# Tokens as (image, channel) rows, a convolution on row halves, and other issue orders in an attention and Mamba-2 kernel

**Trace summary.** One profiled execution on the slowest core, in us unless ns is written; L12 is line 12 of the kernel. 1 busy time (PEld: TensorE's weight loads), 2 busy tenths in 40 slices (PEclk: granted clock), 3 DMA queues, 4 the chain that ended last, 5 costly groups with the idle time before them and its releaser, 6 DMA issues.

```text
span 60.9 us, 1013 instructions
## 1 busy us (share of the span) xinstructions
PE 50.4 (83%) x330; PEld 33.5 (55%) x330; DVE 37.6 (62%) x141; ACT 25.2 (41%) x62; POOL 19.5 (32%) x42
## 2 busy tenths in 40 slices
PE   0999699967976969972899999999999999983700
PEld 0226267956945937632386545877477478752500
DVE  0075639869697693899963894660726997371530
ACT  0610650799708073262575313353590363120110
POOL 6900699900044044059500000029922100404000
PEclk9999999999999999999999999999999999999655
DMA  0880000000000000000000000000000000002002
GB/s 0 187 302 0 0 0 0 0 0 0 0 0 11 0 5 0 0 0 0 0 0 0 0 0 0 0 16 0 0 0 0 0 0 0 0 0 86 0 0 86
DMA packets 868, 1.06 MB, mean 17 GB/s; under 512 B 96, under 2 KB 736, under 8 KB 864
## 3 DMA queue, kind: packets, MB, share of 16 engines
q1 hardware_dynamic: 576, 0.53, 3.3%
q10 hardware_dynamic: 288, 0.48, 2.1%
HBM read 0.74 MB, written 0.26 MB: 17 GB/s over the span
## 4 chain that ended last, share of the span: by engine, by line
PE 61%; DVE 15%; issue 8%; ACT 6%; POOL 3%; POOLq 1%; DVEq 0%; ACTq 0%
PE bank L1041 11%; PE bank L854 8%; PE bank L938 5%; PE bank L1026 3%; PE bank L985 3%; PE bank L904 3%; PE bank L1090 3%; PE bank L1006 3%; DVE u L591 2%; PE bank L1083 2%; PE bank L1065 2%; DVE s L680 2%; PE bank L970 2%; PE bank L886 2%; PE bank L1099 2%
## 5 line engine op out<-in xcount | busy, mean ns | idle before, releaser
L282 POOL TENSOR_SCALAR_AFFINE_SELECT am<-a 128x512 f32<-128x512 f32 x8 | 5.3, 694 | 14.0 <-DVE a L672 14.0
L854 PE MATMUL bank<-busy 128*128 128x512 bf16 x20 | 7.3, 480 | 1.9 <-POOL busy L238 1.4
L1041 PE MATMUL bank<-am,after 128*128 128x512 f32 x16 | 8.2, 605 | 0.0
L430 ACT ACTIVATE decay<-bank 128x512 f32<-128x512 f32 x8 | 4.8, 594 | 5.5 <-PE bank L1041 5.5
L297 POOL TENSOR_TENSOR yrs<-yve,minus_half 128x2 f32<-128x2 f32 x4 | 3.2, 799 | 9.7 <-DVE yve L741 9.7
L277 POOL TENSOR_TENSOR lrs<-lve,minus_half 128x2 f32<-128x2 f32 x4 | 2.8, 699 | 8.7 <-DVE lve L583 8.7
L713 DVE TENSOR_TENSOR att<-decay,gm 128x512 f32<-128x512 f32 x8 | 5.1, 683 | 0.7 <-ACT decay L430 0.7
L854 PEld LDWEIGHTS bank<-busy 128*128 128x128 bf16 x20 | 2.2, 119 | 4.7 <-issue 3.0
L938 PE MATMUL bank<-vals,probT 128*128 128x65 f32 x32 | 4.0, 277 | 0.4 <-ACT probT L379 0.3
L938 PEld LDWEIGHTS bank<-vals,probT 128*128 128x128 f32 x32 | 3.7, 191 | 0.9 <-issue 0.5
L374 ACT ACTIVATE prob<-bank,neg_max 128x256 f32<-128x256 f32 x8 | 3.2, 480 | 1.9 <-DVE neg_max L560 1.9
(11 more groups left out here) (143 smaller groups left out, 107.8 us busy)
## 6 DMA issues: line engine op xcount, KB each, us to landing
params_late<-in_late ACTq DMA_DIRECT2D x1, 341.0 KB, 3.7
out<-res SPq DMA_DIRECT2D x2, 128.0 KB, 1.7
params_early<-in_early SPq DMA_DIRECT2D x1, 129.0 KB, 3.5
xc<-in_x ACTq DMA_DIRECT2D x1, 128.0 KB, 2.8
xc<-in_x SPq DMA_DIRECT2D x1, 128.0 KB, 2.6
```

The source lines that it names most:

```text
L282: nc.gpsimd.affine_select(out=am[:, p, k, :, :], in_=a[:, p, k, :].unsqueeze(2).to_broadcast([128, NH, T]), compare_op=ALU.is_ge, fill=0.0 ...
L430: nc.scalar.activation(decay[:, p, k, :, :].rearrange("p h t -> p (h t)"), ps_S[(K * p + k) % len(ps_S)][:, :], ACT.Exp).then_inc(s_decay, 1)
L854: mm(where[:, 0:min(columns, 512)], busy[:, 0:128], busy[:, 0:min(columns, 512)], start=True, stop=True)
L1041: mm(ps_S[(K * p + k) % len(ps_S)][:, :], after[:, :], am[:, p, k, :, :].rearrange("p h t -> p (h t)"), start=True, stop=True).then_inc(s_ ...
```

**Old kernel.**

| what | before |
|---|---|
| median of 2 timed runs | 63.54 us (62.76 to 64.33) |
| profiled execution | 62.71 us, span 60.9 us |
| TensorE busy | 50.4 us, 83% of the span |
| VectorE busy | 37.6 us, 62% |
| ScalarE busy | 25.2 us, 41% |
| GpSimd busy | 19.5 us, 32% |

**Computes.**

```python
x = x + proj(softmax(q @ k) @ v)               # q, k, v from group_norm(x); x: (4, 64, 256)
u = layer_norm(tokens(x)) * norm_g + norm_b    # over 64 channels
z, xBC, dt = split(u @ in_w.T)                 # 64, 128, 4
dt = softplus(dt + dt_bias)
xBC = silu(causal_depthwise_conv4(xBC) + conv_b)
xs, Bm, Cm = split(xBC)                        # 64, 32, 32
A = -exp(A_log)                                # 4 heads of 16 channels
state = state * exp(dt * A) + (dt * xs) Bm     # for each token
y = (state @ Cm + Dp * xs) * silu(z)
out = (y * rsqrt(mean(y * y) + EPS) * rms_w) @ out_w.T
gate = sigmoid(se2(relu(se1(mean_over_tokens(out)))))
return x + out * gate
```

**Modification.** The rows of `u` and `uc` now hold (image, channel), with 256 tokens as columns. The projections to z and dt take both images in one matmul against block weights. The convolution takes each tap and each image by itself, on 64 of the 128 rows, into a bank for each image; its bias comes from a matmul of one row, and the factor 0.5 of the silu is in its weights. Those weights are made by one matmul against diagonal taps. The waits of `attend` on hT and on the weights are dropped, the products and the carried state use 32 rows, the segment sums have two banks instead of three, and all four lists of calls are in another order. The parameters of the second block have 750 columns instead of 682.

```diff
 WARM = {
     ("start", 0): 4096,
     ("group", 0): 2048,
-    ("project_dt", 0): 1024,
-    ("transpose_s", 0): 1024,
-    ("attend", 1): 512,
-    ("chunk_state", 1): 512,
+    ("transpose_u", 0): 512,
+    ("transpose_s", 0): 512,
+    ("transpose_s", 1): 512,
+    ("segment_sums", 0, 0): 512,
     ("segment_sums", 1, 2): 512,
-    ("segment_sums", 1, 3): 512,
 }
...
-        ps_S = [bank[1], bank[2], bank[3]]
+        ps_S = [bank[1], bank[2]]
...
 # ScalarE
             def layer_affine(p):
...
-                nc.scalar.activation(uc[0:C, p, :, TAPS - 1:TAPS - 1 + N],
-                                     ps_uT[0:C, :].rearrange("p (b n) -> p b n", b=BP), ACT.Identity,
-                                     scale=pl[0:C, L_NG:L_NG + 1], bias=pl[0:C, L_NB:L_NB + 1])\
-                    .then_inc(s_uclo, 1)
+                nc.scalar.activation(uc[:, p, LEAD:LEAD + N], ps_uT[:, 0:N], ACT.Identity,
+                                     scale=pl[:, L_NG:L_NG + 1], bias=pl[:, L_NB:L_NB + 1]).then_inc(s_uc, 1)
...
-                nc.scalar.activation(half_t[:, p, :, :].rearrange("p b n -> p (b n)"), cv, ACT.Tanh,
-                                     scale=0.5, bias=half_bias[:, 0:1]).then_inc(s_half_t, 1)
-                nc.scalar.activation(half_v[:, p, :, :].rearrange("p b n -> p (b n)"), cv, ACT.Identity,
-                                     scale=0.5, bias=half_bias[:, 0:1]).then_inc(s_half_v, 1)
+            def conv_tanh(p, b):
+                act.wait_ge(s_conv, BP * p + b + 1)
+                nc.scalar.activation(half_t[:, p, b, :], ps_conv[b][:, 0:N], ACT.Tanh).then_inc(s_half_t, 1)
 # VectorE
-                    nc.vector.tensor_scalar(u[:, p, k, :, :],
-                                            h[:, p, k, :].unsqueeze(1).to_broadcast([128, 2, C]), lmv[:, p, k, 0:1],
+                    nc.vector.tensor_scalar(u[:, p, i, b, :], h[:, p, k, :], lmv[:, p, k, 0:1],
                                             lrs[:, p, b, i:i + 1], ALU.subtract, ALU.mult).then_inc(s_u, 1)
...
+            def conv_silu(p, b):
+
+                dve.wait_ge(s_half_t, BP * p + b + 1)
+                nc.vector.scalar_tensor_tensor(s[:, p, b, :], half_t[:, p, b, :], 1.0, ps_conv[b][:, 0:N],
                                                ALU.add, ALU.mult).then_inc(s_s, 1)
...
             softplus(0, 7)
+            conv_silu(0, 1)
             softplus(0, 8)
+            dt_argument(1)
             softplus(0, 9)
             softplus(0, 10)
...
+            sum_of_squares(1, 1)
+            finish(0)
             rms_scale(1, 0)
-            finish(0)
-            gated(1, 1)
-            sum_of_squares(1, 1)
             rms_scale(1, 1)
             finish(1)
 # TensorE
             def attend(p, b):
-                if b == 0:
+                if p == 0 and b == 0:
                     pe.wait_ge(s_vals, PAIRS)
...
-                    else:
-                        pe.wait_ge(s_hT, p)
...
             def project_dt(p):
...
-                for k in range(K):
-                    i, b = divmod(k, BP)
-                    at = TAPS - 1 + T * i
-                    last = mm(ps_dt[:, NH * k:NH * k + NH], uc[0:C, p, b, at:at + T],
-                              pl[0:C, L_WDT:L_WDT + NH], start=True, stop=True)
+                for i in range(NT):
+                    at = LEAD + T * i
+                    last = mm(ps_dt[:, BP * NH * i:BP * NH * (i + 1)], uc[:, p, at:at + T],
+                              pl[:, L_WDT:L_WDT + BP * NH], start=True, stop=True)
                 last.then_inc(s_dtp, 1)
 
             def project_z(p):
...
+                mm(ps_z[:, N:2 * N], pl[:, L_WZ:L_WZ + 128], uc[:, p, LEAD:LEAD + N],
+                   start=True, stop=True).then_inc(s_zp, 1)
+
+            def conv_bias(p):
...
                 for b in range(BP):
-                    last = mm(ps_z[:, N:2 * N], pl[:, L_WZ + 128 * b:L_WZ + 128 * b + 128],
-                              uc[:, p, b, TAPS - 1:TAPS - 1 + N], start=(b == 0), stop=(b == BP - 1))
-                last.then_inc(s_zp, 1)
+                    mm(ps_conv[b][:, 0:N], pl[0:1, L_CBROW:L_CBROW + 128], half_row[0:1, :],
+                       start=True, stop=False)
 
             def convolve(p):
...
-                for j in range(2):
-                    last = mm(ps_conv[:, :], conv_w[:, j, :], uc[:, p, :, 2 * j:2 * j + N],
-                              start=(j == 0), stop=(j == 1))
-                last.then_inc(s_conv, 1)
+                pe.wait_ge(s_uc, p + 1)
+                for j in range(TAPS):
+                    for b in range(BP):
+                        rows = slice(C * b, C * b + C)
+                        last = mm(ps_conv[b][:, 0:N], conv_w[rows, j, :], uc[rows, p, j:j + N],
+                                  start=False, stop=(j == TAPS - 1))
+                        if j == TAPS - 1:
+                            last.then_inc(s_conv, 1)
...
             transpose_u(0)
+            conv_weights()
+            transpose_h(0)
             project_dt(0)
+            transpose_h(1)
+            conv_bias(0)
+            project_z(0)
             convolve(0)
-            project_z(0)
-            transpose_h(1)
+            transpose_u(1)
+            weights()
+            project_dt(1)
             transpose_s(0)
+            project_z(1)
+            products(0)
             segment_sums(0, 0)
-            transpose_u(1)
-            products(0)
             segment_sums(0, 1)
-            project_dt(1)
+            conv_bias(1)
             segment_sums(0, 2)
-            convolve(1)
             segment_sums(0, 3)
-            project_z(1)
             chunk_state(0)
             chunk_output(0, 0)
             chunk_output(0, 1)
+            convolve(1)
             carried(0)
```

More of the change, by code:

```diff
@@ L16 @@
 OC = C + HID
-UP = N + TAPS
+LEAD = TAPS - 1
+UP = N + LEAD
 EPS = 1e-5
@@ L35 @@
 L_NG, L_NB, L_RMS, L_D, L_CONVB, L_SE2B, L_SE1B = 0, 1, 2, 3, 4, 5, 6
[L36 to L39, removed]
+L_CONVW, L_DTB, L_ALOG, L_INW, L_WZ, L_WDT = 8, 12, 16, 20, 148, 276
+L_OUTW, L_OUTWT, L_SE1T, L_SE2T = 284, 412, 476, 492
+L_PICK, L_CBROW = 620, 622
+L_COLS = 750
 def artanh_coefficients(degree):
@@ L83, in attention_mamba_kernel @@
         mix = sb("mix", [128, 2, 128])
-        conv_in = sb("conv_in", [128, TAPS, C])
-        conv_w = sb("conv_w", [128, 2, 128])
+        tap_diag = sb("tap_diag", [128, TAPS, 128])
+        conv_w = sb("conv_w", [128, TAPS, 128])
+        half_row = sb("half_row", [1, N])
         skip_d = sb("skip_d", [128, BP, NH, BP, HD])
@@ L118, in attention_mamba_kernel @@
         lrs = sb("lrs", [128, PAIRS, BP, NT])
[L119 to L121 removed]
+        u = sb("u", [128, PAIRS, NT, BP, C])
+        uc = sb("uc", [128, PAIRS, UP])
         half_t = sb("half_t", [128, PAIRS, BP, N])
@@ L175, in attention_mamba_kernel @@
         ps_y = [bank[5], bank[7]]
-        ps_hT = bank[5]
+        ps_tapped = bank[1]
+        ps_excited = bank[2]
+        ps_hT = [bank[4], bank[5]]
         ps_uT = bank[6]
-        ps_conv = bank[7]
+        ps_conv = [bank[7], bank[3]]
         ps_dt = bank[0]
@@ L269, in _ @@
                                     pattern=[[1, 128]], channel_multiplier=-1).then_inc(s_masks, 1)
-            nc.gpsimd.memset(cs[:, :, :, :], 0.0).then_inc(s_pad, 1)
+            nc.gpsimd.memset(half_row[:, :], 0.5).then_inc(s_row, 1)
+            pool.wait_ge(s_late, 16)
+            pool.wait_ge(s_ident, 1)
+            nc.gpsimd.tensor_tensor(
+                tap_diag[:, :, :], ident[:, :].unsqueeze(1).to_broadcast([128, TAPS, 128]),
+                pl[:, L_CONVW:L_CONVW + TAPS].unsqueeze(2).to_broadcast([128, TAPS, 128]), ALU.mult)\
+                .then_inc(s_taps, 1)
+            for b in range(BP):
+                nc.gpsimd.tensor_tensor(
+                    skip_d[:, b, :, b, :], ident[:, 0:C].rearrange("p (h d) -> p h d", h=NH),
+                    pl[:, L_D:L_D + 1].unsqueeze(2).to_broadcast([128, NH, HD]), ALU.mult).then_inc(s_diag, 1)
             nc.gpsimd.memset(state[:, :, :, :, :, :], 0.0).then_inc(s_pad, 1)
@@ L306, in _ @@
             masked_decay(0, 2)
+            wide_decay(0)
             masked_decay(0, 3)
-            wide_decay(0)
             masked_decay(1, 0)
@@ L311, in _ @@
             masked_decay(1, 2)
+            wide_decay(1)
+            rms_rstd(0, 0)
             masked_decay(1, 3)
-            rms_rstd(0, 0)
-            wide_decay(1)
             rms_rstd(0, 1)
@@ L383, in h_copy, with conv_weights @@
                 act.wait_ge(s_hTp, p + 1)
-                nc.scalar.activation(hT[:, p, :], ps_hT[:, 0:N], ACT.Copy).then_inc(s_hT, 1)
+                nc.scalar.activation(hT[:, p, :], ps_hT[p][:, 0:N], ACT.Copy).then_inc(s_hT, 1)
+            def conv_weights():
+                act.wait_ge(s_wconvp, 1)
+                nc.scalar.activation(conv_w[:, :, :].rearrange("p k c -> p (k c)"), ps_tapped[:, :], ACT.Copy,
+                                     scale=0.5).then_inc(s_wconv, 1)
```

(219 more changed lines are left out.)

75 lines of the change are left out of this document (23 added, 52 removed).

**Outcome.** The kernel now needs 4.6% less time.

| what | before | after |
|---|---|---|
| median | 63.86 us (62.71 to 64.73) | 61.02 us (59.49 to 62.02) |
| ratio | 1 | 0.9539, 95% interval 0.9459 to 0.9618 |
| ratio, second measurement | 1 | 0.9486, 95% interval 0.9389 to 0.9583 |
| profiled execution shown here | 62.71 us, span 60.9 us | 59.93 us, span 58.2 us |
| TensorE busy, first attention to last output projection | 37.43 of 40.76 us | 37.16 of 38.33 us |

The changed kernel is faster by about 5%.

What follows compares the result with a forecast made beforehand. The prediction took TensorE to bound the kernel where the change acts, from 30.20 to 44.50 us. Its terms, -1.4 - 1.25 - 1.2 + 0.6 = -3.25 us, gave 60.3 us, range 58.2 to 62.9.

Steps and rivals of the forecast that it cites:

- the wait on hT: Ahead of the full stretch: pair 1's attention no longer waits for the copy of hT, worth about 1.0 us.
- pair 1 behind that: In pair 1: fewer waits and fewer warming matmuls, put at 1.2 us saved.
- +0.6 at the end: At the kernel's end: finish(0) now stands ahead of pair 1's last scaling, costing 0.6 us.
- The step that failed: Pair 1's transposes, dt and z move ahead of the first segment sum, halved, taking 2.5 us off the full stretch.
- the 1.4 forecast: Net saving on TensorE's full stretch: 2.5 us of pieces leave, about 1.1 us of convolution comes back.
- a shorter affine step and dt: Ahead of the full stretch: the 0.77 us affine step shrinks by about 0.35 us, dt by another 0.5.
- pair 1's dt argument: On VectorE, it now sits inside pair 0's softplus chain, which gives about 0.6 us back.
- The row halves of the convolution: In the convolution: eight 256-column matmuls on 64 rows each overlap, taking 2.0 us against 1.72.
- the rival of a convolution in series: Convolution's row halves run one after another, 3.4 us a pair; with softplus delay about 64.9 us; no separate chance given.
- The rival of a softplus chain that delays every segment sum: Softplus chain, broken up by calls waiting for pair 1, delays every sum; with serial convolution about 64.9 us; no separate chance.
- The bias matmuls: In the convolution: two bias matmuls of 256 columns cost what z costs, 0.86 us.

**Why the prediction was right, and where its sum was not.**

**The main cause.** The kernel became faster because pair 1's attention starts 2.29 us earlier (16.81 instead of 19.10 us), by the order of the calls in the attention part and the dropped wait on hT, the transposed copy of pair 0's attention result. The kernel before with this part alone, in its old row layout and its old order behind, took 0.960 of its time (0.9479 to 0.9721), most of the way to the changed kernel's 0.9486 (0.9389 to 0.9583). The changed kernel with this part undone took 62.13 us where the changed kernel took 59.93 and the kernel before 62.71.

**Two halves of it.** In the kernel before, TensorE computed both pairs' scores, then the transposes of x and the values, and ScalarE copied the values behind them; pair 0's transposes of the probabilities came at 13.15 us, after the second copy. In the changed kernel the transposes of x run while TensorE would wait for the normalised input, and each pair's values are computed ahead of its scores; those transposes begin at 12.07 and pair 0's attention at 13.44 instead of 14.59, 1.15 us earlier. With the attention part alone put into the kernel before it began at 13.31. The other half lies between the two attentions, 4.51 us before and 3.37 after, and is the wait on hT: with the wait put back alone, pair 1's attention began 1.04 us later, 0.97 counted from pair 0's. For the last 0.17 us no run stands alone; a warming matmul of 0.38 us ahead of pair 1's attention fell away too.

**The time was right, in part by luck.** 60.3 us was forecast, in a range of 58.2 to 62.9, and 61.02 was measured. The sum was -3.25 us; the span of the two profiled executions fell by 2.70. Put beside the stages, the forecast had -1.0 for the wait on hT, -1.65 from pair 0's u transposes to pair 1's first segment sum, -1.2 for pair 1 behind that, and +0.6 at the end. Measured were -1.08, +0.37, -1.72 and +0.88, and -1.15 ahead of attention, for which the forecast had nothing.

**The step that failed.** The prediction let pair 1's u transposes, dt and z go from between pair 0's segment sums into the stretch ahead of them, "where TensorE still waits", and took them as free there. From pair 0's first segment sum to pair 1's, the kernel did become 1.54 us shorter (13.57 to 12.03), near the 1.4 forecast, though not by the pieces listed alone: the products (0.89 us) left this stretch as well, and pair 1's s transposes (0.60) came into it. But the stretch ahead, forecast to shrink by 0.25 us (a shorter affine step and dt, less what pair 1's dt argument gives back), grew by 1.91. TensorE had been idle there for 2.04 of 7.89 us, and the change put 3.36 us more work into it: besides pair 1's pieces the products (1.08), pair 0's bias (1.06) and the new weight matmul (0.86), none of which the sum had charged to it. With pair 1's pieces alone put back between the sums, the kernel took 0.9511 of before (0.9405 to 0.9616) instead of 0.9486, a difference inside the noise, and its last output projection ended 0.48 us later; on the chain, moving them is worth no more than that.

**The step that was missing.** The sum had no term for the order of the first projections, scores and values, though the diff showed it; it was worth 1.15 us. By chance this made up for more than half of the 2.02 us by which the part from pair 0's u transposes to pair 1's first segment sum missed its forecast.

**Terms that held.** The wait on hT was put at 1.0 us and measured 0.97 to 1.04. The row halves of the convolution overlap: eight 64-row matmuls took 1.98 and 1.93 us, 2.0 forecast; one after another, at the 0.43 us of a z matmul with as many columns, they would take 3.4 us by estimate. That rules out the rival of a convolution in series. The Trainium skill's page "TensorEngine Tiling (Array Packing)", section "Theoretical Speedup", states up to twofold for a dimension of at most 64; the trace shows 3.4 / 1.98, or 1.7. The rival of a softplus chain that delays every segment sum did not come either: TensorE was busy for all 4.85 us of pair 0's sums, and idle for 0.16 us just ahead of them. The end grew by 0.88 us (0.6 forecast). On the chain there the last step of finish(0), from 52.65 us, stands ahead of both of pair 1's scalings, of which one was done earlier before; how much of the 0.88 is finish(0) was not tried. Pair 1's stretch from its first segment sum to the last output projection lost 1.72 us (1.2 forecast). Of that, 0.44 us are s transposes that now stand ahead of it and so no gain; two warming matmuls less (0.44 us) and 0.27 us less idle time are others, and for the rest no cause was shown.

**Terms that were mis-sized.** The affine step fell from 774 to 564 ns, 0.21 us and not 0.35. The bias matmuls took 1.06 us a pair and not 0.86.

**The layout.** With the new layout and the old order everywhere, four executions took 62.83 to 66.56 us, no less than before. In the one with a trace, weight matmuls ahead of attention and slower matmuls at the start cost 2.42 us, so the layout's small effect has no exact size. On TensorE it saved 2.2 us in dt, z and transposes and spent 2.3 on the bias. Between the first attention and the last output projection TensorE worked 37.43 us before and 37.16 after; what fell is its idle time, from 3.33 to 1.17 us.

**What to carry to other kernels.**

When a diff reorders everything, cut both chains at the same work and take differences by stage before crediting any: a stretch that shrinks by 4 us may have handed its work to its neighbours. Work moved ahead of a full stretch gains only as much as the engine was idle there, so sum up everything that the change puts into the same gap: here 3.36 us of work went into 2.04 us of idle time. In a kernel whose busiest engine is full to the end, look first at the earliest wait: an earlier start there is kept almost in full. Here, with the attention part undone, the u transposes began 2.43 us later, the first segment sum 2.33 and the kernel took 2.20 us more.

**What the runs showed of the hardware that was not expected.**

In the changed kernel with the wait on hT put back, TensorE was busy for 2.79 of 3.10 us, then waited 0.74 us for the copy; the granted clock was 0.70 over the next 2.72 us and 0.60 over the 2.24 behind, in the one execution with a trace. Without the wait it was 1.00 there. The wait alone does not explain it: the kernel before waits 0.56 us for the same copy, then runs a warming matmul, and its clock stayed at 1.00. In the kernel before with the new attention part alone, the clock was 0.61 over pair 0's convolution, right after 2.51 busy us out of 2.90. The Trainium skill's page "TensorE: Matmul & The Clock Gate", section "Part 1: The HAM clock gate", states that the clock has two levels, 1.2 and 2.4 GHz; 0.61 over a stretch is then a mean of the two. The trace agrees roughly: the same matmuls took 3.12 us there and 1.72 at 1.00 for pair 1, 0.55 of the time.

The granted clock can read 1.00 while matmuls run at half their rate: in one execution of the changed kernel the four 512-column warming matmuls ahead of the first projections took 1.82 us on the chain (0.455 each, 1.1 columns a ns) and in another 0.97 (2.1 columns a ns), and both stretches show 1.00. Together with the transposes of x behind them (0.85 against 0.44 us) and a start 0.26 us later, this moved the first projections from 7.42 to 8.94 us.

A matmul that contracts over one row was no cheaper than one over 128: the two 256-column bias matmuls took 1.06 us, and z's two of 256 columns in the kernel before took 0.86.
